# A graph network on one core: lending every third turn's last tile to SyncE, and the edge table in 17 parts

**Trace summary.** How to read it: one execution, slowest core, us unless ns; L and a number is a source line. 1 busy time by engine, 2 the same in 40 slices (tenths; PEclk the granted TensorE clock), 3 DMA queues, 4 the chain that set the end, 5 groups by cost and what they waited for, 6 DMA issues and landing times.

```text
span 6485.5 us, 133021 instructions
## 1 busy us (share of the span) xinstructions
PE 5085.2 (78%) x25722; PEld 3998.8 (62%) x25723; DVE 3953.7 (61%) x10739; ACT 1581.0 (24%) x3108; POOL 3887.4 (60%) x4125
## 2 busy tenths in 40 slices
PE   6666667888878888888899977777777777778998
PEld 4565555777767677777555556666656566664554
DVE  4222224777777777777766655665556666666665
ACT  1111112333333333333200023333333333330000
POOL 6777776777777677777300047777767777770000
PEclk8777777999999999999999987888887877889999
DMA  3222223555555455545688745555545555557876
GB/s 93 63 67 71 70 69 88 139 137 141 138 139 140 128 137 136 135 133 138 202 286 285 243 137 137 139 139 139 139 128 137 135 138 134 139 136 260 279 272 199
DMA packets 719148, 966.98 MB, mean 149 GB/s; under 512 B 103155, under 2 KB 601199, under 8 KB 718543
## 3 DMA queue, kind: packets, MB, share of 16 engines
q0 software_dynamic: 131872, 271.19, 19.2%
q10 hardware_dynamic: 481717, 354.21, 17.1%
q1 hardware_dynamic: 105210, 338.21, 15.6%
HBM read 608.12 MB, written 361.06 MB: 149 GB/s over the span
## 4 chain that ended last, share of the span: by engine, by line
POOL 48%; PE 22%; issue 22%; DMA 6%; DVE 1%; ACT 1%; ACTq 1%; POOLq 0%; DVEq 0%; SPq 0%
POOL bulk L648 48%; PE sum L990 8%; PE msg L990 7%; DMA bulk<-h_table,srcT_i 4%; PE sum L1075 2%; PE msg L1086 1%; DMA bulk<-in_x_dram,srcT_i 1%; PE agg L964 1%; PE lin L937 1%; PE iota_ps L1114 1%; DMA bulk<-adjacency_n 0%; PE lin L1115 0%; DMA bulk<-adjacency_w 0%; PE lin L1007 0%; ACTq L688 0%
## 5 line engine op out<-in xcount | busy, mean ns | idle before, releaser
L648 POOL DMA_INDIRECT bulk<-h_table,srcT_i x3276 | 3098.2, 946 | 1669.2 <-issue 968.8
L1075 PE MATMUL sum<-bulk 128*128 128x128 f32 x8320 | 1581.9, 318 | 1023.8 <-DMA bulk<-h_table,srcT_i 649.9
L1075 PEld LDWEIGHTS sum<-bulk 128*128 128x128 f32 x8320 | 1260.2, 213 | 1305.5 <-DMA bulk<-h_table,srcT_i 604.8
L1315 DVE TENSOR_TENSOR acc<-msg,acc 128x16 f32 x4160 | 726.3, 175 | 1751.9 <-PE msg L1086 1249.3
L779 ACT ACTIVATE bulk<-sum 128x512 f32<-128x512 f32 x1040 | 621.1, 597 | 2235.8 <-PE sum L1075 2122.1
L749 ACT ACTIVATE bulk<-agg 128x392 f32<-128x392 f32 x1664 | 824.8, 496 | 1316.9 <-PE agg L964 1279.0
L648 POOL DMA_INDIRECT bulk<-in_x_dram,srcT_i x819 | 774.2, 945 | 277.5 <-issue 255.2
L1086 PE MATMUL msg<-bulk,mix_w 128*128 128x128 f32 x4992 | 848.5, 330 | 102.8 <-ACT bulk L779 90.7
L1086 PEld LDWEIGHTS msg<-bulk,mix_w 128*128 128x128 f32 x4992 | 790.9, 240 | 172.1 <-issue 162.2
L1303 DVE TENSOR_TENSOR bulk<-iota_ps,keyT 128x512 f32<-128x512 f32 x1040 | 669.8, 686 | 276.5 <-issue 246.1
L1430 DVE TENSOR_TENSOR bulk<-bulk 128x1792 f32<-128x1792 f32 (+1 forms) x384 | 688.1, 1792 | 214.9 <-DMA bulk<-adjacency_n 94.5
(11 more groups left out here) (176 smaller groups left out, 1998.8 us busy)
## 6 DMA issues: line engine op xcount, KB each, us to landing
adjacency_w<-bulk ACTq DMA_DIRECT2D x416, 392.0 KB
adjacency_n<-bulk ACTq DMA_DIRECT2D x416, 392.0 KB
bulk<-adjacency_w SPq DMA_DIRECT2D x147, 896.0 KB, 4.6
bulk<-adjacency_n SPq DMA_DIRECT2D x147, 896.0 KB, 4.9
lent<-h_table SPq DMA_DIRECT2D x6656, 0.5 KB
bulk<-h_table,srcT_i POOLq DMA_INDIRECT x3276
lent<-in_x_dram SPq DMA_DIRECT2D x1664, 0.5 KB
bulk<-adjacency_w SPq DMA_DIRECT2D x49, 448.0 KB, 4.2
```

Of the source, the lines that this page charges most:

```text
L648: nc.gpsimd.indirect_dma_start(out=rows_in[:, s, :], out_offset=None, in_=rows_of[:, :], in_offset=bass.IndirectOffsetOnAxis(ap=srcT_i[:, ...
L1075: last = nc.tensor.matmul(SUM[q % 2][:, t * KEYS:(t + 1) * KEYS], rows_in[:, 4 * q + t, :], onehot[:, 4 * q + t, :], start=True, stop=True)
L1315: nc.vector.tensor_tensor(acc[:, at], MSG[h][:, s * WIN:(s + 1) * WIN], acc[:, at], ALU.add).then_inc(added, 1)
```

**Timings so far.**

- median of 3 runs: 6490.84 us (6489.58 to 6493.91)
- the profiled execution's own time: 6487.63 us
- its span: 6485.5 us
- TensorE, VectorE, GpSimd, ScalarE busy: 5085.2, 3953.7, 3887.4, 1581.0 us
- chain that ended last, by engine: GpSimd 48%, TensorE 22%, issue 22%, DMA 6%
- the same, by line: `bulk` L648 on GpSimd 48%
- gathers issued by GpSimd (L648): 3276 + 819
- rows fetched by SyncE (L468): 6656 + 1664
- tiles placed by SyncE (L477): 65

**Computes.**

```python
def rel_graph_conv(h, src, dst, etype, coef, bases, loopw, bias):
    hs = h[src]                                   # the gather
    c = coef[etype]
    m = c[:, 0:1] * (hs @ bases[0])
    for b in range(1, bases.shape[0]):
        m = m + c[:, b:b + 1] * (hs @ bases[b])
    agg = jax.ops.segment_sum(m, dst, num_segments=h.shape[0])
    return agg + h @ loopw + bias

def _rgcn_layer(x, W, SW, b, src, dst, rel):
    xt = jnp.einsum('nd,rde->rne', x, W)
    msg = xt[rel, src]
    agg = jax.ops.segment_sum(msg, dst, num_segments=x.shape[0])
    return jax.nn.relu(agg + x @ SW + b)
```

**Patch.** The constant `QUAD` becomes 3: the last tile of every third turn goes to SyncE, 17 times a layer, and turn 52 has none. The edge table is laid in `QUADS` parts, so now in 17. The list of lent sources is cut to the 51 turns, the waits of TensorE and SyncE count turns and lendings apart, and a division by three is a multiplication by 683 and a division by 2048.

```diff
-QUAD = 4
+QUAD = 3
 QUADS = TURNS // QUAD
+assert all(n * 683 // 2048 == n // QUAD for n in range(QUAD * TURNS))
...
             sp.dma_start(lend_at[:, :].rearrange("o (n e) -> o n e", e=D),
-                         src[0:TILES * D].rearrange("(n o e) -> o n e", o=QUAD * RING, e=D)[QUAD * RING - 1:QUAD * RING, :, :]).then_inc(lent_in, 16)
+                         src[0:QUADS * QUAD * RING * D].rearrange("(n o e) -> o n e", o=QUAD * RING, e=D)[QUAD * RING - 1:QUAD * RING, :, :]).then_inc(lent_in, 16)
...
-            def place(n, K):
+            def place(n, K, turns):
 
                 sp.wait_ge(lent_landed, sp.snap(K * (16 * D) + 16 * D))
                 apart(sp)
-                sp.wait_ge(summed[3], sp.snap(K * QUAD + QUAD))
+                sp.wait_ge(summed[3], sp.snap(turns + (n * QUAD + QUAD)))
...
                 def lend_pass(p, laying):
                     K = sp.snap(P * (REL_BEFORE[l] * QUADS) + p * QUADS)
+                    turns = sp.snap(count(P, p, REL_BEFORE[l], 0))
                     for n in range(QUADS):
                         fetch(l, n, sp.snap(K + n))
-                        place(n, sp.snap(K + n))
+                        place(n, sp.snap(K + n), turns)
                         if laying:
                             table_part(n)
...
+                    lent_by = [None]
+
                     def opened(p):
                         pe.wait_ge(pass_opened, P * r + p + 1)
                         apart(pe)
+                        lent_by[0] = pe.snap(P * (r * QUADS) + p * QUADS)
...
-                        gathers_there = pe.snap((i * 3 + 2) // QUAD * 16 + (gathers(RING - 1) * r + 16))
-                        lent_there = pe.snap((k + 1) // QUAD * 16 + 1)
+                        gathers_there = pe.snap((i * ((QUAD - 1) * 683) + (QUAD - 2) * 683) // 2048 * 16 + (gathers(RING - 1) * r + 16))
+                        lent_there = pe.snap(lent_by[0] * 16 + (i * 683 + 683) // 2048 * 16 + 1)
```

**After the run.** The edit cost 1.0% of the run time.

The changed kernel takes 6555.02 us (median of 6, 6553.19 to 6566.74) beside 6490.21 us for the kernel before in the same runs (median of 6): a ratio of 1.0104, 95% interval 1.0091 to 1.0117, so 65 us or 1% slower. The profiled execution took 6563.79 us with a span of 6562.0 us. It is one of the longer ones: in the stretch between the third and the fourth relational layer the granted TensorE clock was 0.95 where the kernel before had 0.97, and the stretch is 9.3 us longer. The change does not touch the instructions of that stretch; in the kernels of the experiments it took 632.7 to 636.4 us at 0.96, against 640.5 us here and 631.2 us before.

What follows compares the result with a forecast made beforehand. GpSimd's gathers set the pace, but in the first layer SyncE, held by 391-row pieces, would bound the kernel: +108 - 8 - 20 = +80 us, so 6570 us, between 6510 and 6612, with a 0.78 chance of slower.

Steps and rivals of the forecast that it cites:

- main step: First layer: 22 pieces of 391 rows, each on one DMA engine at 22 GB/s, hold SyncE about 200 us.
- The first layer, forecast to end 108 us later: First layer: sixteen SyncE rounds take about 1,075 us where GpSimd needs 940, so it ends about 108 us later.
- The 8 us that the late weight part cost come back: End of the first layer: GpSimd's 10.41 us wait for the last weight part goes, giving 8 us.
- The later layers, forecast to give 20 us: Four later layers: SyncE's 56.5 us round just fits 58.7 us, so four fewer gathers per layer give 20 us.
- the full 25: All five relational layers: four gathers of 1.25 us fewer in each, 20 in all, 25 us.
- 28 us come back behind it: After the first layer's gathers: 8 us from the late weight part and 20 us from the four later layers.

**Why the prediction was right, and the step of it that missed.**

The forecast was 6570 us, slower; measured were 6555.02 us beside 6490.21 us. Its main step, that the pieces of the edge table would hold SyncE in the first layer, was right and worked out ahead; the smaller terms of its sum were off, and one step failed.

**The main cause.** The edge table is laid in as many parts as there are lendings, so lending every third turn in place of every fourth also cut its source and destination pieces to 391 or 392 rows. A piece of 391 = 17 x 23 rows moves on a single DMA engine, at 22 GB/s (in the kernel before, a piece of 739 rows moving alone kept the 16 engines busy by a share of 0.07, which is one engine's worth), and the next transfer that SyncE issues is held for 8 to 11 us. There are 22 such pieces ahead of the first layer's last fetch, and GpSimd had to stand still for the late tiles, 13.58 us at the worst. With the cuts moved to steps of 16 rows and nothing else altered, the kernel took 6469.93 us, 0.9973 (0.9962 to 0.9984) of the kernel before on the same chip. By the ratios the lending is worth 17.5 us and the change as a whole cost 67.5 us, by the medians 14 and 65 us; so the pieces cost about 80 to 85 us. The Trainium skill, page DMA: Bandwidth & Descriptors, section "Why a DMA increments its semaphore by 16 and not by 1", states that a DMA is shared among the largest number of engines up to 16 that divides the slowest dimension of both its sides. The runs here agree: 385 rows (divisor 11) left no hold, 489 rows (divisor 3) one of 3.66 us, and 391 and 739 rows moved at 22 GB/s.

**It was read from the kernel before.** The forecast took a hold that cost nothing there (fetches of 64.62 us behind 739 rows, 48.32 us behind 738) as a warning for a shorter period. That was right on both halves: with the 739-row pieces recut, the kernel before took 1.0001 times as long (0.9991 to 1.0010), as a four-turn period of 79 us had room for 65 us of fetching. A three-turn period is 58.7 us, and SyncE's round in the first layer without a hold is 54.5 us: 4 us of room for holds of 8.

**The first layer, forecast to end 108 us later, ended 84.5 us later.** This is the term that was mis-sized. The forecast put a hold at 9 to 11 us, all of it added to the round, some 200 us in sum. With a weight piece in the part, measured rounds are 62.0 to 62.5 us with one 391-row piece and 70.9 to 72.8 with two, against 54.5 without, so about 8 us for one and 16 to 18 for two (the first four rounds, without a weight piece, are some 2 us shorter). The sixteen rounds took 1,050 us (76.16 to 1125.91) where 1,075 were forecast; less sixteen times 54.5 that is 178 us of holding, 8.1 us a piece. With the destination pieces alone left at 391 rows they took 988 us and the kernel 6489.45 us, so the cost goes by the piece.

**"The 8 us that the late weight part cost come back": this step failed.** At the end of the first layer of the kernel before, GpSimd waited 10.41 us for the last piece of the edge table, and the forecast took most of that as a gain. GpSimd did start the second layer's gathers sooner after the first layer's last one, 18.2 us behind it in place of 28.1. But its next refill has to wait for TensorE, which before that turns the lists that were gathered from the table: that wait was 11.02 us, against 3.86 before. Counted to this refill, the second layer came 52.5 us behind the last gather of the first in place of 54.8: 2.3 us came back. In the kernel before with its pieces recut the wait for the table was gone, this other one grew from 3.86 to 8.62 us, and the time stayed. The kernel before shows why. VectorE stands between the gathered lists and TensorE, and it first prepares weights and biases of the next layers; when it came to the lists, it waited only 0.97 us for them:

```profile
1084.00 1.89 DVE L1379 TENSOR_SCALAR row_key<-bulk 128x1664 int32<-128x1664 int32 x1 [0.97 <-DMA bulk<-edge_rows,at_i]
```

With the pieces recut VectorE began on the lists at 1082.50 us, and TensorE on turning them at 1091.22 in place of 1092.75. So all but 1 to 2 us of the 10.41 lay beside the path.

**The later layers, forecast to give 20 us.** They fit, as forecast: a round of SyncE is 57.3 us against 58.7, and GpSimd runs through the fourth without a gap of over 0.5 us and through the third and the fifth with one each, of 1.48 and 1.25 us. But the changed kernel's layers three to five were only 2.4, 4.2 and 2.4 us shorter, and the second was 3.8 us longer, where about 5 us less had been put for each. In the kernel with the pieces recut, layers three to five are 4.3, 4.8 and 3.6 us shorter than before, close to four gathers of 1.25 us each, but the first two give only 4.3 us together, counted up to the start of the third. Of the 10 us by which GpSimd begins the second layer sooner, 7.4 us go in the wait just named (11.22 us against 3.86), and 3 us at the next border, where the wait for the stored rows is 19.59 us in place of 16.59. Over the five layers that is 17 us between the two traces, beside 14 to 17.5 us in the times; the full 25 did not come.

**Where the errors went.** The first layer was put 23 us too high, and the forecast let 28 us come back behind it, where 84.5 less the 65 of the medians leaves about 20. The two errors have opposite signs, and it is luck that they did: without the second the sum would have been 23 us off, with both it came within 15 us. The spans of the two profiled executions differ by 76.5 us, of which 9.3 belong to the mean layer between the third and the fourth relational ones, at a granted clock of 0.95 in place of 0.97, and why it was granted less is not shown. The two rows below are that stretch in the changed kernel and in the one before (us, busy times, clock, DMA share, GB/s).

```profile
3231.50:3872.00 640.50, 606.67 (x1840) 325.53 (x1839) 408.41 (x446) 45.08 (x107) 0.01 (x1) 0.95 0.75 256
```

```profile
3153.30:3784.50 631.20, 597.30 (x1840) 319.16 (x1840) 408.47 (x447) 44.85 (x107) 0.02 (x1) 0.97 0.76 259
```

What stays open: whether the hold comes from the transfers sharing one engine's queue or from the unit that hands the rows out. A one-row transfer and a piece of 512 rows were held alike, which does not tell the two apart, and no run tried it.

**What to carry to other kernels.**

When a count that divides work is changed, look up everything that is divided by it: here a constant of the lending also cut a table into pieces of 17 x 23 rows. Check the outer row count of each DMA for a large divisor up to 16, and move the cuts to steps of 16 where it has none. It cost nothing where the holds had been hidden (1.0001 of the time), and here it was worth about 80 us, as the engine that issued the pieces had something urgent behind them. A hold that is hidden today has a price as soon as the period shrinks: compare the engine's whole round, holds and all, with the new period, not with the old one. And an idle time at a stage's border is a gain only if the next wait behind it does not end later.

**What the runs showed of the hardware.**

- A DRAM-to-DRAM transfer of 391 or 739 rows of 512 bytes ran at 22 GB/s, with 739 rows alone at a busy share of the 16 engines of 0.07, one engine's worth, and the DMA instruction issued behind it took 7.7 to 9.8 us in most cases instead of 0.6 to 0.8, whether it was a destination piece of 391 rows, a weight piece of 512, or a fetch of a single row (8.16 us for the first row fetched behind the first part, in place of 0.22). Behind 739 rows it was 16.6 us, for the first row of the fetch at 571.20 us: in step with the rows (0.0225 us a row; 391 would give 8.8). Behind 489 rows it was 3.66 us.
- Pieces of 385 rows were issued in 0.75 to 0.84 us (once 0.92) with nothing held, against 0.6 us in most cases for 384 or 400: with a divisor like 11 the count cost the issuer next to nothing.
- Two single-engine pieces in a row held both instructions behind them, and where both fell on single instructions the second took longer: 7.92 and 10.61 us in the fifth part.
